# Two PSUM banks for the convolution's products and a bank of their own for batch 0's score maxima

**Profiler page.** One profiled execution on the slowest core, in us unless ns is written; L12 is line 12 of the kernel. 1 busy time (PEld: TensorE's weight loads), 2 busy tenths in 40 slices (PEclk: granted clock), 3 DMA queues, 4 the chain that ended last, 5 costly groups with the idle time before them and its releaser, 6 DMA issues. The chain is left out here.

```text
span 1625.0 us, 30403 instructions
## 1 busy us (share of the span) xinstructions
PE 1517.1 (93%) x11596; PEld 1014.1 (62%) x11596; DVE 1060.9 (65%) x2085; ACT 722.8 (44%) x1272; POOL 577.3 (36%) x632
## 2 busy tenths in 40 slices
PE   2899998898899889999999999999998999999998
PEld 2556765655566567777777777778884444444444
DVE  4765545555555667777868786865456876876766
ACT  2231122111211145556655555556665655465554
POOL 2120001000110267713360236000994654556555
PEclk6899999999999999999999999999999999999999
DMA  8330100110000167932251134000223443344443
GB/s 212 97 112 23 29 26 17 30 33 27 21 14 19 30 132 170 178 64 61 60 118 40 47 79 118 15 24 1 66 84 98 128 128 99 120 133 133 138 130 106
DMA packets 143775, 128.44 MB, mean 79 GB/s; under 512 B 86838, under 2 KB 124174, under 8 KB 142606
## 3 DMA queue, kind: packets, MB, share of 16 engines
q1 hardware_dynamic: 127053, 110.62, 26.3%
q0 software_dynamic: 2272, 12.06, 2.5%
q10 hardware_dynamic: 14304, 3.81, 1.2%
HBM read 106.21 MB, written 5.28 MB: 69 GB/s over the span
## 5 line engine op out<-in xcount | busy, mean ns | idle before, releaser
L973 ACT ACTIVATE region_c<-ps 128x720 f16<-128x720 f32 (+1 forms) x228 | 175.6, 770 | 252.8 <-PE ps L1864 252.7
L845 POOL TENSOR_TENSOR region_k<-region_c,region_k 128x480 f16<-128x480 f32 x198 | 217.6, 1102 | 174.5 <-ACT region_k L1095 174.5
L1339 DVE TENSOR_TENSOR region_c<-ps,region_c 128x720 f16<-128x720 f32 (+1 forms) x228 | 205.9, 903 | 93.9 <-ACT ps L974 91.4
L1698 PE MATMUL ps<-region_k 128*128 128x360 f16 (+1 forms) x752 | 242.8, 323 | 5.2 <-ACT m L952 5.2
L1700 PE MATMUL ps<-region_k 128*128 128x360 f16 (+1 forms) x752 | 242.0, 322 | 0.0
L1699 PE MATMUL ps<-region_k 128*128 128x360 f16 (+1 forms) x752 | 241.9, 322 | 0.0
L1344 DVE TENSOR_REDUCE region_c<-ps 120x1 f32<-120x512 f32 x252 | 173.4, 688 | 85.8 <-PE ps L1829 83.7
L728 POOL TENSOR_TENSOR vare<-mv,eps 120x6 f32<-120x6 f32 x20 | 4.0, 198 | 497.3 <-DVE mv L1246 497.3
L1890 PE MATMUL ps<-region_k,region_c 128*120 128x129 f16 (+1 forms) x1368 | 180.2, 221 | 0.0
L1891 PE MATMUL ps<-region_k,region_c 128*120 128x128 f16 (+1 forms) x1368 | 179.3, 220 | 0.0
L974 ACT ACTIVATE ps<-ps 128x720 f32<-128x720 f32 (+1 forms) x228 | 174.4, 765 | 0.0
(11 more groups left out here) (277 smaller groups left out, 2822.7 us busy)
## 6 DMA issues: line engine op xcount, KB each, us to landing
gates<-gates_dram SPq DMA_DIRECT2D x384, 120.0 KB, 2.8
region_c<-in_k SPq DMA_DIRECT2D x56, 256.0 KB, 2.9
region_c<-in_v SPq DMA_DIRECT2D x56, 256.0 KB, 3.1
region_c<-in_WcT POOLq DMA_DIRECT2D x8, 1024.0 KB, 6.5
region_c<-in_experts SPq DMA_DIRECT2D x18, 352.0 KB, 3.0
gates<-band_dram SPq DMA_DIRECT2D x26, 189.0 KB
region_c<-in_k POOLq DMA_DIRECT2D x14, 256.0 KB, 3.0
region_k<-region_c SPq DMA_TRANSPOSE x120, 3.1
```

The source lines that it names most:

```text
L845: g.tensor_tensor(a_lo[u], ac[u], a_hi[u], ALU.subtract).then_inc(s["a_lo_ready"], 1)
L973: a.activation(halves(p_hi[u][0:parts]), st, ACT.Exp).then_inc(s["p_hi_ready"], 1)
L1339: v.tensor_tensor(halves(p_lo[u][0:parts]), two(2 * u, parts), halves(p_hi[u][0:parts]), ALU.subtract).then_inc(s["lo_ready"], 1)
L1698: mm(o, wh[:, m, j], xh[:, j:j + w], start=(j == 0), stop=False)
```

**Timings so far.**

| | before |
|---|---|
| median of 3 runs | 1616.63 us (1615.47 to 1623.19) |
| the profiled execution's own time | 1626.76 us |
| its span in the profile | 1625.0 us |
| granted TensorE clock, mean | 0.972 |
| TensorE (PE) busy | 1517.1 us, 93% |
| VectorE (DVE) busy | 1060.9 us, 65% |
| ScalarE (ACT) busy | 722.8 us, 44% |
| GpSimd (POOL) busy | 577.3 us, 36% |

**Task.**

```python
def _L0_tok_ref(x, Wl, bl, bias, Wc, bc, W2, b2):
    ...
    w = jax.nn.softmax(logits, axis=-1)
    xg = x.reshape(Bq, Tq, H, d)[:, jnp.clip(pos, 0, Tq - 1)]
    y = jnp.einsum('bthk,btkhd->bthd', w, xg).reshape(Bq, Tq, Cq)
    y = y.transpose(0, 2, 1) + bias[None, :, None]
    z = jax.lax.conv_general_dilated(y, Wc, (1,), 'VALID', dimension_numbers=('NCH', 'OIH', 'NCH'))
    z = z + bc[None, :, None]
    z = jax.nn.selu(z.transpose(0, 2, 1))
    return z @ W2.T + b2

def _L1_attn_ref(q, k, v, w_qkvs, fc_w, fc_b, gamma, beta):
    ...
    scores = jnp.einsum('bqd,bkd->bqk', qh, kh) / temperature
    attn = jax.nn.softmax(scores, axis=2)
    out = jnp.einsum('bqk,bkd->bqd', attn, vh)
    ...

h = _L0_tok_ref(x, ...)
h = h + _L0_attn_ref(_layernorm(h, axis=-1), ...)
h = h + _L0_ffn_ref(_layernorm(h, axis=-1), ...)
h = h + _L1_attn_ref(_layernorm(h, axis=-1), L1_attn_k, L1_attn_v, ...)
h = h + _L1_ffn_ref(_layernorm(h, axis=-1), ...)
```

**Change tried.** The products of the convolution no longer have a bank for each of the three, but alternate between banks 0 and 1 over all batches, so that a product starts once the one two before it has been read. Batch 0's maxima leave the turns of bank 3: in batch 2 they use bank 2 alone; in batch 3 the even ones bank 2 and the odd ones, from quarter 6 on, bank 3, in which there is no mixing left then. Their schedule changes from 40 and 45 to 28 and 57, in batch 3 with two in one quarter at every fourth, the second behind the quarter's matmuls and VectorE's reduction of it behind the reading of a product. They have semaphores of their own (first_ps, first_free). The last maximum moves from quarter 44 to 45 of batch 3, and the shifts on VectorE from quarter 46 to 47, behind the reading of the last product and its SELU. At the start of the second stage the first key scores, in banks 0 and 1, wait for the read of the last product, and the last down projections also for the last maximum.

```diff
--- before.py
+++ after.py
@@ @@
 
 def max_steps(b):
 
-    if b not in (B - 2, B - 1):
+    first = [at for at in range(QUARTERS) if at % 12 in (1, 2, 3, 5, 6, 9, 10)]
+    if b == B - 2:
+        return list(zip(first, range(len(first))))
+    if b != B - 1:
         return []
-    spread = [at for at in range(QUARTERS) if at % 12 not in (0, 8)]
-    if b == B - 2:
-        return list(zip(spread, range(len(spread))))
-    return [(at, len(spread) + at) for at in range(R * NCH + 1 - len(spread))]
+    times = sorted(list(range(QUARTERS - 2)) + [at for at in range(QUARTERS - 2) if at % 12 in (2, 6, 10)])
+    return list(zip(times, range(len(first), R * NCH + 1)))
+
+
+def max_slot(n):
+
+
+    last = dict((k, at) for at, k in max_steps(B - 1))
+    return 3 if last.get(n, 0) >= 6 and (n % 2 or n == R * NCH) else 2
+
+
+def slot_before(n):
+
+    return max([k for k in range(n) if max_slot(k) == max_slot(n)], default=None)
 
 
 def side_steps(b):
@@ @@
     attn = [(ATTN, b - 1, *x) for x in ATTN_STEPS] if b else []
     mix = [(MIX, b + 1, *x) for x in MIX_STEPS] if b + 1 < B else []
     steps = [(at, (MIX, 0, *x)) for at, x in WEIGHTS_AT.items()] if b == 0 else []
-    steps += [(at - 0.5, (MAX, 0, "max", n)) for at, n in max_steps(b)]
     if b == B - 1:
-        steps.append((QUARTERS - 2, (MAX, 0, "shift", 0)))
+        steps.append((QUARTERS - 1, (MAX, 0, "shift", 0)))
     for row, (first, last) in ((mix, MIX_SPAN), (down + attn, ATTN_SPAN)):
         times = [LONG.get(x[2:], 1) for x in row]
         steps += [(first + sum(times[:n]) * (last - first) // sum(times), x) for n, x in enumerate(row)]
@@ @@
 
     steps = side_steps(b)
     for i in range(QUARTERS):
-        yield (i // 12, i // 4 % 3, i % 4, [x for at, x in steps if at == i - 0.5],
-               [x for at, x in steps if at == i])
+        yield i // 12, i // 4 % 3, i % 4, [n for at, n in max_steps(b) if at == i], [x for at, x in steps if at == i]
 
 
 def shared_turns():
...
@@ @@
             piece = wc_f[n % 2].rearrange("p (t c) -> p t c", c=128)
             return piece[:, 0:8], piece[:, 8:16]
 
+        def product_bank(b, m, p):
+
+            return (MC * b + m + p) % 2
+
         def attn_banks(b):
 
             return 4
...
@@ @@
                     pool.wait_ge(s_tail, 32)
                 if c > 1:
 
-                    pool.wait_ge(s["shared_full"], SHARED[MAX, 0, "max", R * (c - 1) - 1][0])
+                    pool.wait_ge(s["first_ps"], R * (c - 1))
                 g.tensor_copy(k16[c % 2][:, 0:n], src).then_inc(s["k16_ready"], 1)
                 pool.wait_ge(s["k16_ready"], c + 1)
                 if c + 1 < NCH:
@@ @@
                 stage_keys(c)
             for b in range(1, B):
                 work = [(at + 0.25, "power", 3 * (b - 1) + x[3] + 1) for at, x in side_steps(b) if x[2] == "stats"]
-                work += [(at - 0.25, "keys", n // R + 1) for at, n in max_steps(b) if n % R == 0 and 0 < n < R * NCH]
+                work += [(at + 0.1, "keys", n // R + 1) for at, n in max_steps(b) if n % R == 0 and 0 < n < R * NCH]
                 for _, what, n in sorted(work):
                     if what == "power":
                         power_of_variance(n)
...
@@ @@
 
             def product_done(b, m, p):
 
+                bk = product_bank(b, m, p)
                 dve.wait_ge(s["prod_full"], 3 * (MC * b + m) + p + 1)
                 if p == 0:
-                    own.link(v.tensor_scalar(even_sb, bank(0)[:, 0:HALF + 1], 1 / W_SCALE, None, ALU.mult))
+                    own.link(v.tensor_scalar(even_sb, bank(bk)[:, 0:HALF + 1], 1 / W_SCALE, None, ALU.mult))
                     dve.sem_inc(s["prod_free"], 1)
                 elif p == 1:
-                    v.scalar_tensor_tensor(out=z_even, in0=bank(1)[:, 0:HALF], scalar=1 / W_SCALE,
+                    v.scalar_tensor_tensor(out=z_even, in0=bank(bk)[:, 0:HALF], scalar=1 / W_SCALE,
                                            in1=even_sb[:, 0:HALF], op0=ALU.mult, op1=ALU.add)
-                    own.link(v.scalar_tensor_tensor(out=z_odd, in0=bank(1)[:, 0:HALF], scalar=-1 / W_SCALE,
+                    own.link(v.scalar_tensor_tensor(out=z_odd, in0=bank(bk)[:, 0:HALF], scalar=-1 / W_SCALE,
                                                     in1=even_sb[:, 1:HALF + 1], op0=ALU.mult, op1=ALU.subtract))
                     dve.sem_inc(s["prod_free"], 1)
                     selu(b, m, 0, z_even)
                 else:
-                    own.link(v.scalar_tensor_tensor(out=z_odd, in0=bank(2)[:, 0:HALF], scalar=1 / W_SCALE,
+                    own.link(v.scalar_tensor_tensor(out=z_odd, in0=bank(bk)[:, 0:HALF], scalar=1 / W_SCALE,
                                                     in1=z_odd, op0=ALU.mult, op1=ALU.add))
                     dve.sem_inc(s["prod_free"], 1)
                     selu(b, m, 1, z_odd)
@@ @@
 
             def first_maximum(n):
 
-                turn, bk = shared(0, "max", n, MAX)
-                dve.wait_ge(s["shared_full"], turn)
-                if n < R * NCH:
-                    own.link(v.tensor_reduce(mx0[:, n % R, n // R + 1:n // R + 2], bank(bk, P), AX, ALU.max))
-                else:
-                    own.link(v.tensor_reduce(mx0[:, :, 0], bank(bk, P)[:, 0:R * TAIL].rearrange("p (r k) -> p r k", r=R),
-                                             AX, ALU.max))
-                dve.sem_inc(s["dve_read"], 1)
+                dve.wait_ge(s["first_ps"], n + 1)
+                if n == R * NCH:
+                    v.tensor_reduce(mx0[:, :, 0], bank(3, P)[:, 0:R * TAIL].rearrange("p (r k) -> p r k", r=R), AX, ALU.max
+                                    ).then_inc(s["first_free"], 1)
+                    dve.wait_ge(s["first_free"], n + 1)
+                    return
+                dst = mx0[:, n % R, n // R + 1:n // R + 2]
+                v.tensor_reduce(dst, bank(max_slot(n), P), AX, ALU.max).then_inc(s["first_free"], 1)
 
             for what, k in MIX_ALONE:
                 mix(0, what, k)
             dve.wait_ge(s["const_in"], CONST_IN)
             for b in range(B):
                 for m, p, quarter, early, steps in layer_order(b):
-                    for *_, n in early:
+                    for n in early[:1]:
                         first_maximum(n)
                     if quarter == 3:
                         product_done(b, m, p)
+                    for n in early[1:]:
+                        first_maximum(n)
                     for kind, at, what, k in steps:
                         if kind == MIX:
                             mix(at, what, k)
@@ @@
                 if n == 0:
                     pe.wait_ge(s["q_done"], 1)
                 pe.wait_ge(s["k16_ready"], n // R + 1)
-                _, bk, left, _ = SHARED[MAX, 0, "max", n]
-                pe.wait_ge(s[left[0]], left[1])
-                if n < R * NCH:
-                    last = mm(bank(bk, P), q_hi[:, 0, n % R * P:(n % R + 1) * P], k16[n // R % 2], start=True, stop=True)
+                slot, left = max_slot(n), slot_before(n)
+                if left is not None:
+
+                    pe.wait_ge(s["first_free"], left + 1)
+                elif slot == 3:
+
+                    pe.wait_ge(s["dve_read"], SHARED[DOWN, B - 2, "h", 1][3])
+                q, keys = q_hi[:, 0, n % R * P:(n % R + 1) * P], k16[n // R % 2]
+                if n == R * NCH:
+                    for r in range(R):
+                        last = mm(bank(3, P)[:, r * TAIL:(r + 1) * TAIL], q_hi[:, 0, r * P:(r + 1) * P],
+                                  keys[:, 0:TAIL], start=True, stop=True)
                 else:
-                    for r in range(R):
-                        last = mm(bank(bk, P)[:, r * TAIL:(r + 1) * TAIL], q_hi[:, 0, r * P:(r + 1) * P],
-                                  k16[NCH % 2][:, 0:TAIL], start=True, stop=True)
-                last.then_inc(s["shared_full"], 1)
+                    last = mm(bank(slot, P), q, keys, start=True, stop=True)
+                last.then_inc(s["first_ps"], 1)
 
             def conv(b, m, p, quarter, early):
 
                 n = (EV, OD, EV)[p]
                 if quarter == 0:
                     turn = 3 * (MC * b + m) + p
-                    if turn >= 3:
-                        pe.wait_ge(s["prod_free"], turn - 2)
+                    if turn >= 2:
+                        pe.wait_ge(s["prod_free"], turn - 1)
                     if m == 0:
                         pe.wait_ge(s["y_ready"], 3 * b + p + 1)
                     if b == 0 and p == 0:
@@ @@
                     if b == 0 and p == 2:
                         pe.wait_ge(s["wc_ready"], 2 * (m + 1))
                 w = HALF + (p == 0)
-                o = bank(p)[:, 0:w]
+                o = bank(product_bank(b, m, p))[:, 0:w]
                 xh, xl = ys[b % 2][p]
                 wh, wl = wc[p]
                 for j in range(4 * quarter, min(4 * quarter + 4, n)):
                     if j % 4 == 2:
```

(16 more changed lines are left out.)

**Forecast.** TensorE was taken to set the pace from 284 to 562 us, where its waits are lost time. 18 + 2 - 4 = 16 us less, 1616.6 - 16 = 1600.6 us; predicted 1601 us, range 1593 to 1611 us.

**Outcome.** The kernel now needs 1.3% less time.

| | before | after |
|---|---|---|
| median | 1616.05 us (1613.48 to 1623.19) | 1599.14 us (1595.04 to 1600.16) |
| ratio, 95% interval | | 0.9866 (0.9845 to 0.9888) |
| the profiled execution's own time | 1626.76 us | 1600.16 us |

The change makes the kernel 16.9 us, 1.3%, faster. The two profiled executions lie 26.6 us apart, since that of before was 10.7 us above its median; differences read from this pair are therefore taken from single waits, not from whole stages, where they matter.

The account below looks back on a forecast made before the run.

Parts of the forecast that it names:

- 18 us of waits at the maxima taken away: Batches 2 and 3: of TensorE's 23.1 us of waits at batch 0's maxima in bank 3, about 18 us go.
- 2 us of clock: Two stretches with such stalls, granted 0.89 and 0.86 of full clock: an estimated 6 us, of which 2 us counted as gain.
- 4 us lost at the change of stage: Shifts behind the last product and its SELU, needed before the last down projections: 4 us loss, last product's read wait included.
- the 5 us that it left over: Rest of the 23.1 us beyond about 18: comes back as the attention chain's own waits once TensorE is ahead sooner.
- Nothing for the two product banks: Two-bank convolution lets VectorE lag one product instead of two; no lag that long seen, so nothing counted.
- the 15 us it was put at: Convolution: length of one product, about 15 us, by which VectorE may lag with two banks.
- The rival that had VectorE a product behind in batch 3: Twelve more reductions put VectorE behind at each SELU; maxima keep half their waits: about 1657 us, milder 1630; slower 0.05.
- its 48 us: The slower case's term for nearly every convolution waiting 1 us for its bank; 48 + 4 - 12 is 40 us more.
- the forecast's figure for them: Shifts on VectorE at the change of stage: they took 0.25 and 3.61 us before the change.

**Why the prediction was right.**

The forecast was 16 us less (1600.6 us), by 18 us of waits at the maxima taken away, 2 us of clock, and 4 us lost at the change of stage. Measured were 16.9 us less, 1599.14 against 1616.05 us, ratio 0.9866 (0.9845 to 0.9888).

**The main cause is that batch 0's maxima no longer stand in line in bank 3: neither behind the side steps' reads nor, in batch 3, each behind the one before.** TensorE sets the pace in batches 2 and 3, and it waited 23.1 us at the maxima's matmuls: 7.7 us for VectorE's read of an apply step of the mixing, 1.7 us for the copy of a band step, 13.7 us for reads by which VectorE takes a maximum. After the change it waits 5.4 us there: 17.7 us less, where 18 had been forecast. With the new banks and the old distribution of the maxima (40 and 45) the kernel took 1597.20 us, ratio 0.9843 (0.9815 to 0.9871), with 5.1 us of such waits; that is all of the gain. With the new distribution (28 and 57) in the old bank it took 1614.35 us, ratio 0.9961 (0.9942 to 0.9980), with 21.5 us of such waits. So the distribution moved the waits from batch 2 to batch 3. What it gained with the old bank, 5.9 us, is 1.6 us of these waits and, in its one trace, 3.2 us at the change of stage, where the SELU ran without GpSimd beside it; with the new banks it shows no gain.

**The banks act in two ways, which the prediction did not tell apart.** With all maxima in bank 2 and the old distribution the kernel took 1602.46 us, ratio 0.9877 (0.9857 to 0.9897), with 12.1 us of waits at the maxima. Leaving bank 3, which the mixing and down steps use, thus took 11.0 of the 23.1 us away, most of it in batch 2. In batch 3, however, the maxima had bank 3 nearly to themselves already, and waited for their own last reduction, behind whatever VectorE was doing; there a second bank in turn cut the wait from 8.3 to 1.4 us. By the two ratios that is 0.0034, some 5 us of the gain; the intervals overlap.

**The rest did not come back where the prediction had it.** It put the 5 us that it left over down to the attention chain's own waits, once TensorE is ahead sooner. The chain's waits for ScalarE fell from 6.6 to 5.4 us; the 5.4 us that are left stand at the maxima. What grew is the band step's wait for the read of an apply step, from 3.6 to 6.1 us, and 3.4 us of side steps behind a maximum's read went away.

**The 2 us for the clock were not seen.** The prediction put the granted clock of 0.89 and 0.86 in two stretches down to the waits in them and counted on a gain. In that trace the clock does fall right behind waits: a wait of 3.66 us was followed by 3.67 us at 0.58. But with only the products moved to two banks the same wait was followed by 3.67 us at 1.00, and the batch, with the same waits, took 148.1 instead of 152.9 us; the trace of before is of an execution 10.7 us above the median. Nor did the change end such falls: in its trace the clock was 0.66 in the 5.0 us behind a wait of 2.5 us in batch 2, 0.64 in the 4.7 us behind one of 2.9 us in batch 3, and it fell in the wait for the shifts. What the clock fell short of full (one less the granted clock, times the length), added up over stretches of 10 us from 60 to 680 us, is 11.9 us before and 5.1 us with the two product banks alone, 10.2 and 12.7 us in two executions of the change: no gain. The term was small, so the sum stood. The stretches behind the start of the 4.8 us wait for the shifts (length, TensorE's busy time, granted clock, DMA share, GB/s) show the fall to the lower level, 1.2 GHz:

```profile
548.00:551.00 3.00, 0.00 (x0) 0.94 0.77 202
551.00:554.00 3.00, 2.24 (x7) 0.50 0.56 166
```

The Trainium skill, page "TensorE: Matmul & The Clock Gate", section "HAM oscillation — how this bites in real kernels", has pauses in TensorE's work bring its clock down. By these rows the trace agrees, but with the shifts a quarter earlier the clock stood at 0.50 there too, behind waits of 1.0 and 1.1 us; and waits of up to 3.7 us in batch 2 left it at 1.00 in the execution with the two product banks alone.

**Nothing for the two product banks was right.** Alone they gave a ratio of 0.9996 (0.9977 to 1.0015), and from 60 to 680 us TensorE never waited at the first matmul of a product; the first key scores waited 1.0 us for the last one's read, a wait that the forecast counted among its 4 us. A product is shorter than the 15 us it was put at: batch 2 of before is 152.9 us for 12 of them, 12.7 us each. The rival that had VectorE a product behind in batch 3 (1630 to 1657 us) did not come about; its 48 us took 1 us for each product of all four batches, though the added reductions stand in batch 3, which has 12.

**The 4 us lost at the change of stage were right in place and near in size.** From the read of the last product to that of the first down projection it took 8.9 us before and 13.2 us after, 4.3 us more; TensorE waits 4.8 us for the shifts, which VectorE now makes behind the SELU. A second execution of the change has 14.0 us and 5.5 us. Moved back a quarter the shifts leave 9.4 us. Part of the loss is that they run beside GpSimd: six shifts took 3.67 us after the change and 1.24 us a quarter earlier, where GpSimd was idle. Before they took 3.61 us, with GpSimd busy too, so that the forecast's figure for them held. The whole kernel with the earlier shifts took 1594.89 us, ratio 0.9827 (0.9796 to 0.9857), against 0.9842 (0.9817 to 0.9868) for the change as it is, measured beside other runs of before: that the loss costs the kernel 4 us fits, but is not shown.

**What the terms leave over.** The 17.7 us of waits less 4.3 us are 13.4 of the 16.9 us. All of TensorE's waits from 60 to 680 us add up to 45.1 us before and 30.1 us after, 15.0 us less. On another occasion the difference of the medians was 23.3 us (1622.52 against 1599.26 us), the ratio 0.9842 (0.9817 to 0.9868) where the first had been 0.9866 (0.9845 to 0.9888). The size of the gain is thus known to some us only, and where the part beyond these waits lies stays open.

**What to carry to other kernels.**

Work that fills gaps needs a buffer whose release depends on its own reader alone: when an in-order engine reads the shared buffer for someone else, a filler waits for everything queued ahead of that read, and the pacing engine waits with it. Before spreading such work differently, read who releases its waits; if it is the buffer, moving the work only moves the waits (23.1 to 21.5 us here), while a bank that the main chain can spare (0.9996 without it) takes about half of them away (12.1 us left), and a second one, where the filler waits for its own last read, most of the rest (5.1 us). And where a small step of a slow reader is put behind a long one, look at what the next stage needs first: here six small shifts became 4.8 us of wait. Look also at who works beside it: the same shifts took 1.24 us with GpSimd idle and 3.67 us beside it.

**What the runs showed of the hardware.**

VectorE's elementwise steps on operands in SBUF took up to some four times as long while GpSimd worked beside them. SELU's steps in after, in the middle of batch 3 and 18 us later, when GpSimd has begun to split keys and values (first VectorE alone, then VectorE, then GpSimd):

```profile
514.23 0.35 DVE L1214 TENSOR_SCALAR region_c<-region_c 128x360 f32<-128x360 f32 x1 [0.33 <-ACT region_c L960]
...
532.56 0.75 DVE L1212 TENSOR_SCALAR region_c<-region_c,bc_sb 128x360 f32<-128x360 f32 x1
533.35 1.48 DVE L1214 TENSOR_SCALAR region_c<-region_c 128x360 f32<-128x360 f32 x1
```

```profile
532.38 0.73 POOL L818 CAST region_c<-region_c 128x512 f16<-128x512 f32 x1
533.19 1.16 POOL L819 TENSOR_TENSOR region_c<-region_c 128x512 f16<-128x512 f32 x1
```

The same instruction took 0.35 us and 1.48 us; the second ended 0.5 us after GpSimd's 1.16 us had. It is behind this SELU that TensorE waits 2.9 us for the last reduction but one.

The shifts show the same. In after, with GpSimd busy beside them, the six took 3.67 us (0.27 us the shortest, 1.17 us the longest); a quarter earlier, with GpSimd idle for 6.56 us until 541.61 us, 1.24 us:

```profile
538.17 1.24 DVE L1316 TENSOR_SCALAR shift<-ident,nm 120x120 f16<-120x120 f32 x6
...
541.61 0.61 POOL L816 CAST region_k<-region_c 128x512 f16<-128x512 f32 x1 [6.56 <-DMA region_c<-in_v]
```

So an estimated 2.4 us (3.67 - 1.24) of TensorE's 4.8 us wait for them come with GpSimd's work; a kernel with the shifts at quarter 47 and GpSimd quiet there was not run.

The Trainium skill, page "SBUF — State Buffer", section "SBUF: two separate sides", calls the port pair that VectorE and GpSimd share an "exclusive lock" that the first to come holds for its whole instruction, VectorE where its instruction runs in a two-port mode or has two inputs in SBUF. The trace fits, with 1.48 us instead of 0.35 us beside GpSimd's 1.16 us; it does not show in which mode a step ran.
